# Zeros in TensorE's waits, four-head maxima, doubled stacks and operands in PSUM, in a decoder layer on one core

**Profile.** The page is one execution under the profiler, slowest core; times in us unless marked ns, Lnnn a source line. Parts: engine busy times, 40 slices in busy tenths (PEclk is TensorE's granted clock), DMA queues, the critical chain, the costliest instruction groups (busy, mean ns, idle before and its releaser), DMA issues.

```text
span 304.2 us, 4879 instructions
## 1 busy us (share of the span) xinstructions
PE 270.6 (89%) x1792; PEld 216.5 (71%) x1792; DVE 170.1 (56%) x377; ACT 177.1 (58%) x310; POOL 119.1 (39%) x132
## 2 busy tenths in 40 slices
PE   0969779996999887997878999999999999999995
PEld 0546557664677655876556888889888988898884
DVE  5683561585268782495823454946456642644463
ACT  3289438987987469896648893634536521413320
POOL 4698603685654733699556496002010000000000
PEclk9979989999999999798659999999999999999999
DMA  7970000000001100710000075000000069000002
GB/s 235 369 314 0 3 2 2 2 0 4 0 0 39 35 3 1 245 41 32 1 0 2 0 219 163 1 3 0 0 2 0 2 192 251 8 1 0 3 0 69
DMA packets 11879, 17.08 MB, mean 56 GB/s; under 512 B 1904, under 2 KB 8272, under 8 KB 11856
## 3 DMA queue, kind: packets, MB, share of 16 engines
q1 hardware_dynamic: 11856, 16.78, 17.4%
HBM read 15.63 MB, written 1.08 MB: 55 GB/s over the span
## 4 chain that ended last, share of the span: by engine, by line
PE 70%; ACT 8%; DVE 7%; POOL 5%; issue 5%; DMA 1%; SPq 1%; DVEq 0%; ACTq 0%; POOLq 0%
PE bank L745 28%; PE bank L842 13%; PE bank L758 8%; PE bank L775 5%; PE bank L886 4%; PE bank L752 3%; PE bank L790 3%; DVE negm L571 3%; PE bank L812 2%; PE bank L777 2%; PE bank L794 2%; ACT prob L500 1%; DMA mask_u<-mask 1%; ACT q_t L485 1%; DVE tail L636 1%
## 5 line engine op out<-in xcount | busy, mean ns | idle before, releaser
L392 POOL TENSOR_TENSOR prob_lo<-prob,prob_hi 128x1536 f16<-128x1536 f32 x16 | 49.7, 3108 | 26.5 <-ACT prob_hi L507 26.5
L745 PE MATMUL bank<-x_hi,w_hi 128*128 128x512 f32 x112 | 44.9, 401 | 0.0
L745 PE MATMUL bank<-x_hi,w_lo 128*128 128x512 f32 x112 | 44.2, 394 | 0.0
L745 PE MATMUL bank<-x_lo,w_hi 128*128 128x512 f32 x112 | 44.1, 394 | 0.0
L571 DVE TENSOR_REDUCE negm<-bank 128x2 f32<-128x256 f32 (+1 forms) x64 | 33.5, 554 | 15.2 <-PE bank L777 13.8
L542 ACT CAST h_hi<-h_c 128x512 fp32r<-128x512 f32 x28 | 17.3, 620 | 39.5 <-DVE h_c L722 31.5
L713 DVE TENSOR_TENSOR h_c<-bank,h_s 128x512 f32<-128x512 f32 x28 | 19.3, 689 | 33.1 <-PE bank L745 18.9
L775 PE MATMUL bank<-k_t,q_t 112*128 112x256 f32 x128 | 29.9, 336 | 5.3 <-DVE negm L571 3.4
L842 PE MATMUL bank<-w_hi,h_hi 128*128 128x256 f32 x112 | 32.8, 293 | 0.1
L500 ACT ACTIVATE prob<-bank 128x512 f32<-128x512 f32 x48 | 27.3, 598 | 8.5 <-PE bank L794 8.1
L842 PE MATMUL bank<-w_hi,h_lo 128*128 128x256 f32 x112 | 31.6, 282 | 0.0
(11 more groups left out here) (121 smaller groups left out, 574.2 us busy)
## 6 DMA issues: line engine op xcount, KB each, us to landing
w_raw<-w SPq DMA_DIRECT2D x3, 1792.0 KB, 10.0
comb_b<-comb_dram SPq DMA_DIRECT2D x8, 256.0 KB, 4.0
res<-x SPq DMA_DIRECT2D x4, 256.0 KB, 4.7
ctxt_s<-ctx_t SPq DMA_DIRECT2D x4, 256.0 KB, 4.2
ctx_s<-ctx SPq DMA_DIRECT2D x4, 256.0 KB, 4.5
out<-res SPq DMA_DIRECT2D x8, 128.0 KB, 1.8
comb_b<-comb_dram SPq DMA_DIRECT2D x4, 224.0 KB, 4.7
wqkv_s<-wqkv SPq DMA_DIRECT2D x1, 768.0 KB, 4.8
```

The source lines that it names most:

```text
L392: eng.tensor_tensor(prob_lo[:, b % 2], prob[:, b % 2], prob_hi[:, b % 2], ALU.subtract)\
L745: ins = pe.matmul(dst, a(k), c(k), start=(k == 0 and i == 0), stop=(k == kt - 1 and i == 2))
```

**Timings so far.**

| what the page and the trace show | value |
|---|---|
| TensorE matmul busy | 270.6 us, 89% |
| ScalarE busy | 177.1 us, 58% |
| VectorE busy | 170.1 us, 56% |
| GpSimd busy | 119.1 us, 39% |
| chain that ended last, TensorE's part | 70% |
| mean granted TensorE clock of the span | 0.959 |
| granted clock, 40 to 50 us | 0.83 |
| granted clock, 140 to 160 us | 0.66 |
| TensorE busy, 170 to 270 us | 99.93 of 100 us |
| first weight load of `up` | 165.2 us |

**Task.**

```python
x = x + attn(layernorm(x), Wqkv, Wo)            # RoPE, causal, softmax
x = x + xattn(layernorm(x), ctx_2048, mask)     # softmax over context rows
x = x + ffn(layernorm(x), gate_w, w1, w2, w3, sw1, sw2, sw3)
# ffn: E = 8 experts of I = 176, a shared expert of 352
probs = softmax(xf @ gate_w.T)
topk_p, topk_i = top_k(probs, 2)
comb = (one_hot(topk_i, E) * topk_p[..., None]).sum(axis=1)
h = silu(einsum("nc,eic->eni", xf, w1)) * einsum("nc,eic->eni", xf, w2)
y = einsum("enc,ne->nc", einsum("eni,eci->enc", h, w3), comb)
out = y + silu(xf @ sw1.T) * (xf @ sw2.T) @ sw3.T
```

**Modification.** Every row maximum of the first 128 queries now takes only the first 128 keys, four heads to a bank, so a batch has 12 such steps and not 16. `stk` has two buffers, and ScalarE fills it with two copies, the first of which releases GpSimd's first subtraction. The reciprocals `o_rec` and the gate's `g_exp`, `g_p` and `g_eq` move from SBUF to unused parts of PSUM banks; the gate's comparisons go over both token blocks in one instruction; the negation in `xs` is folded into its product. TensorE gets products of zeros (`early` into `ps_tail`, `late` into `ps_qk`): 16 ahead of all steps, then 30 in `early` and 27 in `late` steps. The order of all engines is another one; below it is TensorE's that is shown, up to `up.7`.

```diff
-FILLS = NT * PAIRS
+FILLS = PAIRS // 2 + PAIRS
...
     "PE": """
+        xt.0 qk.0 v.0 early.2 qk.1 early.3 xt.1 early.6 tr.0 tr.1 qk.2 tr.2 v.1 tr.3 tr.4 qk.3 tr.5 tr.6 early.3
+        tr.7 m.0 m.1 early.1 m.2 m.3 m.4 m.5 m.6 m.7 m.8 m.9 m.10 m.11 early.3 mt.0 early.2 xt.2 tr.8 tr.9 qk.4
+        tr.10 tr.11 s.0 s.1 v.2 tr.12 tr.13 s.2 qk.5 tr.14 tr.15 s.3 s.4 early.1 m.12 s.5 m.13 m.14 s.6 m.15 s.7
+        m.16 m.17 m.18 m.19 pv.0 m.20 m.21 s.8 s.9 m.22 s.10 m.23 early.2 pv.1 mt.1 s.11 tr.16 tr.17 early.2
+        pv.2 s.12 s.13 tr.18 early.2 tr.19 tr.20 tr.21 pv.3 tr.22 s.14 s.15 early.2 tr.23 early.1 ot.0 s.16 m.24
+        wo.0 s.17 s.18 m.25 s.19 m.26 pv.4 m.27 m.28 s.20 s.21 m.29 t2.0 s.22 m.30 xs.0 xt.3 s.23 m.31 m.32 pv.5
+        m.33 qk.6 m.34 m.35 pt.0 pv.6 ro.0 mt.2 qk.7 tr.24 tr.25 pv.7 s.24 tr.26 s.25 v.3 tr.27 t3.0 late.1
+        tr.28 lg.0 tr.29 tr.30 s.26 s.27 late.1 tr.31 late.2 s.28 ct.0 s.29 m.36 ot.1 m.37 m.38 wo.1 s.30 s.31
+        m.39 m.40 s.32 s.33 pv.8 s.34 m.41 m.42 late.3 m.43 m.44 m.45 t2.1 m.46 s.35 m.47 xs.1 mt.3 pv.9 late.6
+        pv.10 s.36 s.37 pt.1 s.38 s.39 ro.1 s.40 pv.11 s.41 s.42 late.2 s.43 late.8 s.44 late.2 t3.1 s.45 late.1
+        pv.12 lg.1 s.46 s.47 pv.13 late.1 up.0 ct.1 pv.14 ot.2 up.1 wo.2 pv.15 up.2 up.3 t2.2 dn.0 xs.2 up.4
+        pt.2 dn.1 up.5 ro.2 dn.2 dn.3 up.6 t3.2 up.7 lg.2 up.8 up.9 ct.2 dn.4 ot.3 dn.5 wo.3 dn.6 dn.7 up.10
+        t2.3 dn.8 xs.3 dn.9 dn.10 pt.3 up.11 ro.3 up.12 up.13 t3.3 dn.11 dn.12 lg.3 up.14 dn.13 ct.3 up.15 up.16
...
+        still = sb("still", [P, 512], BF16)
...
-        o_rec = sb("o_rec", [P, NT, H, 1])
...
-        stk = sa("stk", [P, 2 * H, SLOT], F32R)
+        stk = sa("stk", [P, 2, 2 * H, SLOT], F32R)
...
+        o_rec = ps_out[:, NT * G * 3 * VP:NT * G * 3 * VP + NT * H].rearrange("p (t h o) -> p t h o", t=NT, o=1)
...
+        g_exp, g_p = [ps_tail[:, i * NT * E:(i + 1) * NT * E].rearrange("p (t e) -> p t e", t=NT) for i in (1, 2)]
+        g_eq = ps_tail[:, 4 * NT * E:(4 + E) * NT * E].rearrange("p (t e f) -> p t e f", t=NT, e=E)
...
+            eng.memset(still[:], 0.0).then_inc(s["still_ok"], 1)
...
-                    eng.wait_ge(s["stk_hi"], n + 1)
-                    eng.tensor_tensor(stk[:, 0:H, DH:2 * DH], rot[:, n % 2, 0:H, :], stk[:, 0:H, 0:DH].bitcast(F32),
+                    eng.wait_ge(s["stk_hi"], 2 * n + 1)
+                    eng.tensor_tensor(stk[:, n % 2, 0:H, DH:2 * DH], rot[:, n % 2, 0:H, :], stk[:, n % 2, 0:H, 0:DH].bitcast(F32),
                                       ALU.subtract)
-                    eng.tensor_tensor(stk[:, H:2 * H, 2 * DH:3 * DH], rot[:, n % 2, H:2 * H, :],
-                                      stk[:, H:2 * H, 0:DH].bitcast(F32), ALU.subtract).then_inc(s["stk_lo"], 1)
+                    eng.wait_ge(s["stk_hi"], 2 * n + 2)
+                    eng.tensor_tensor(stk[:, n % 2, H:2 * H, 2 * DH:3 * DH], rot[:, n % 2, H:2 * H, :],
+                                      stk[:, n % 2, H:2 * H, 0:DH].bitcast(F32), ALU.subtract).then_inc(s["stk_lo"], 1)
...
-                    if n:
-                        act.wait_ge(s["st_ps"], 4 * n)
-                    act.copy(stk[:, :, 0:DH], rot[:, n % 2])
-                    act.copy(stk[:, 0:H, 2 * DH:3 * DH], rot[:, n % 2, 0:H, :])
-                    act.copy(stk[:, H:2 * H, DH:2 * DH], rot[:, n % 2, H:2 * H, :]).then_inc(s["stk_hi"], 1)
+                    if n >= 2:
+                        act.wait_ge(s["st_ps"], 4 * (n - 1))
+                    blocks = stk[:, n % 2, :, 0:KROWS].rearrange("p h (a d) -> p h a d", a=3)
+                    both = rot[:, n % 2, :, None, :].broadcast_to([P, 2 * H, 2, DH])
+                    act.copy(blocks[:, 0:H, 0::2], both[:, 0:H]).then_inc(s["stk_hi"], 1)
+                    act.copy(blocks[:, H:2 * H, 0:2], both[:, H:2 * H]).then_inc(s["stk_hi"], 1)
...
             def maxima(n):
 
-                t, j = divmod(n % FILLS, PAIRS)
+                f = n % FILLS
                 dve.wait_ge(s["sm_ps"], n + 1)
-                dve.tensor_reduce(negm[:, t, 2 * j:2 * j + 2],
-                                  ps_st[n % 2][:].rearrange("p (r k) -> p r k", r=2)[:, :, 0:P * (t + 1)],
-                                  AX.X, ALU.max, negate=True).then_inc(s["sm_max"], 1)
-
-            dve.memset(stk[:, :, KROWS:SLOT].bitcast(F32), 0.0)
+                if f < PAIRS // 2:
+                    maxes = negm[:, 0, 4 * f:4 * f + 4]
+                else:
+                    maxes = negm[:, 1, 2 * (f - PAIRS // 2):2 * (f - PAIRS // 2) + 2]
+                dve.tensor_reduce(maxes, ps_st[n % 2][:].rearrange("p (r k) -> p r k", r=maxes.shape[-1]), AX.X, ALU.max,
+                                  negate=True).then_inc(s["sm_max"], 1)
+
...
-                    link(dve.reciprocal(o_rec[:], o_sum[:, :, :, DH:VP]))
+                    link(dve.reciprocal(o_rec, o_sum[:, :, :, DH:VP]))
...
-                                                       C ** -0.5, -3e38, ALU.add, ALU.max, xs_max[:, t:t + 1])
-                    link(ins)
-                    dve.tensor_scalar(xs_neg[:], xs_max[:], -1.0, None, ALU.mult).then_inc(s["xs_ok"], 1)
+                                                       -C ** -0.5, 3e38, ALU.add, ALU.min, xs_neg[:, t:t + 1])
+                    ins.then_inc(s["xs_ok"], 1)
...
-                    link(dve.reciprocal(xs_rec[:], xs_sum[:]))
+                    link(dve.reciprocal(xs_rec[:, :, 0], xs_sum[:]))
                     dve.wait_ge(s["valid_ok"], 1)
-                    link(dve.tensor_scalar(xs_coef[:], xs_rec[:], valid[:, b:b + 1], None, ALU.mult))
+                    link(dve.tensor_scalar(xs_coef[:, :, 0], xs_rec[:, :, 0], valid[:, b:b + 1], None, ALU.mult))
...
-                    link(dve.tensor_reduce(g_sum[:], g_exp[:], AX.X, ALU.add))
+                    link(dve.tensor_reduce(g_sum[:], g_exp, AX.X, ALU.add))
                     link(dve.reciprocal(g_rec[:], g_sum[:]))
-                    link(dve.tensor_tensor(g_p[:], g_exp[:], g_rec[:, :, None].broadcast_to([P, NT, E]), ALU.mult))
-                    for t in range(NT):
-                        one = g_p[:, t, :, None].broadcast_to([P, E, E])
-                        other = g_p[:, t, None, :].broadcast_to([P, E, E])
-                        dve.tensor_tensor(g_gt[:, t], other, one, ALU.is_gt)
-                        ins = dve.tensor_tensor(g_eq[:, t], other, one, ALU.is_equal)
-                    link(ins)
-                    for t in range(NT):
-                        ins = dve.tensor_tensor(g_eq[:, t], g_eq[:, t], earlier[:], ALU.mult)
-                    link(ins)
-                    link(dve.tensor_tensor(g_gt[:], g_gt[:], g_eq[:], ALU.add))
+                    dve.tensor_tensor(g_one[:], g_exp, g_rec[:, :, None].broadcast_to([P, NT, E]), ALU.mult)
+                    link(dve.tensor_tensor(g_p, g_exp, g_rec[:, :, None].broadcast_to([P, NT, E]), ALU.mult))
+                    one = g_one[:, :, :, None].broadcast_to([P, NT, E, E])
+                    other = g_p[:, :, None, :].broadcast_to([P, NT, E, E])
+                    dve.tensor_tensor(g_gt[:], other, one, ALU.is_gt)
+                    link(dve.tensor_tensor(g_eq, other, one, ALU.is_equal))
+                    link(dve.tensor_tensor(g_eq, g_eq, earlier[:, None].broadcast_to([P, NT, E, E]), ALU.mult))
+                    link(dve.tensor_tensor(g_gt[:], g_gt[:], g_eq, ALU.add))
                     link(dve.tensor_reduce(g_rank[:], g_gt[:], AX.X, ALU.add))
-                    dve.scalar_tensor_tensor(out=comb[:], in0=g_rank[:], scalar=2.0, in1=g_p[:], op0=ALU.is_lt,
+                    dve.scalar_tensor_tensor(out=comb[:], in0=g_rank[:], scalar=2.0, in1=g_p, op0=ALU.is_lt,
...
-                t, j = divmod(f, PAIRS)
+                bank4 = ps_st[n % 2][:].rearrange("p (r k) -> p r k", r=4)
                 bank2 = ps_st[n % 2][:].rearrange("p (r k) -> p r k", r=2)
-                for r in range(2):
-                    pe.matmul(bank2[:, r], q_t[0:SHIFT, b % 2, j, r, t * P:(t + 1) * P], k_t[0:SHIFT, b % 2, j, :],
-                              start=(r == 0), stop=False, skip_group_check=True)
-                pe.matmul(bank2[:, :, t * P:(t + 1) * P], ident_b[:],
-                          causal_b[:, None, :].broadcast_to([P, 2, P]), start=False, stop=True,
-                          skip_group_check=True).then_inc(s["sm_ps"], 1)
+                if f < PAIRS // 2:
+                    for i in range(4):
+                        j = 2 * f + i // 2
+                        pe.matmul(bank4[:, i], q_t[0:SHIFT, b % 2, j, i % 2, 0:P], k_t[0:SHIFT, b % 2, j, 0:P],
+                                  start=(i == 0), stop=False, skip_group_check=True)
+                    pe.matmul(bank4, ident_b[:], causal_b[:, None, :].broadcast_to([P, 4, P]), start=False, stop=True,
+                              skip_group_check=True).then_inc(s["sm_ps"], 1)
+                else:
+                    j = f - PAIRS // 2
```

(104 more changed lines are left out.)

**Outcome.** The edit saved 4.1% of the run time.

The changed kernel took 292.82 us, the median of four runs (292.33 to 298.79), beside 304.86 us for the kernel before: a ratio of 0.9592, with a 95% interval of 0.9549 to 0.9634. The forecast was 294.5 us. The ratios given here compare fast runs alone, and where those of the kernel before reach down to 300.4 us, a ratio shows less of a gain than the medians of all runs.

The account below looks back on a forecast made before the run. TensorE was taken to bound the kernel, busy almost without a gap from 170 us on, with gains only ahead of that. Savings of 6 + 3 + 2.6 + 1.5 + 2 - 5 = 10 us gave 294.5 us, range 288 to 300.

Parts of the forecast that it names:

- the stall: On the chain, one product of o_sum and its reciprocals falls from 3.32 to 0.69 us with reciprocals in PSUM: 2.6 us saved.
- Clock: Zeros in TensorE's waits restore full clock: an estimated 6 us within 142.0 to 159.8 us, 3 from 20-25 and 40-50 us.
- Cost of the zeros: 57 products of zeros between real work are 14 us; waits before 165 us cover most, so 5 us are charged.
- Maxima: Per batch 12 reductions replace 16; with four handovers fewer, about 1.5 us saved in batch 0, where they are the chain.
- The 2 us forecast for later batches: In the batches after batch 0, shorter matmuls for the maxima save TensorE an estimated 2 us in all.

**Why the total was right and its largest term was not.**

The time was forecast as 294.5 us and came out as 292.8: faster, and within the range. Its terms were not all right.

**The main cause.** Two thirds of the gain come from the smaller parts of the change, without any zeros. With the four-head maxima, the two stacks and the operands in PSUM, in the old order and without zeros, the kernel took 297.07 us against 305.34: 8.3 of the 12 us. Two profiles show where this lead over the kernel before grew. The third batch's product of o_sum and its reciprocals started 4.6 us earlier (146.26 for 150.83) and ended 7.2 us earlier, as it took 0.69 us for 3.31, and the first `up` product started 8.4 us earlier. So 2.6 us are the stall; how the rest divides among the maxima, the second stack, the gate's shorter steps and the clock was not measured. The last 4.2 us come from the new order (297.9 to 293.7 us with all parts in), and that order needs the zeros: without them it took 304.6 us, as much as the kernel before. The order and the zeros have no share each that could be added up.

**Clock, forecast 9 us by products of zeros.** This is the step that failed. With 5 us of cost, the sum had the zeros gain 4 us by themselves. That the three stretches at reduced clock (20 to 25, 145 to 150 and 155 to 160 us) would go was right: the changed kernel ran them at 1.00. That the zeros would be what wins them was wrong for the old order, since zeros alone gave 306.6 us against 305.8, and the other parts alone already reached a mean clock of 0.986 (0.959 before). Zeros alone held the clock as well, at 0.981 or above, but at least a part of the time went into waits that they leave in place: in their profile a gate instruction of VectorE took 3.19 us for 0.29 behind one of GpSimd, and TensorE waited 4.6 us for its result. In the new order the zeros are worth more than forecast, 11 us (304.6 without them, 293.7 with them).

In the kernel before, the clock fell behind waits. These are the stretches of 5 us ahead of the two longest falls, with TensorE busy for 3.82 and 1.93 us; the clock falls within them and then stays at half, to 149.5 and 159.5 us:

```profile
140.00:145.00 5.00, 3.82 (x35) 3.51 (x36) 1.62 (x6) 2.72 (x5) 5.00 (x3) 0.74 0.02 7
150.00:155.00 5.00, 1.93 (x12) 1.29 (x9) 4.07 (x4) 2.25 (x5) 3.10 (x1) 0.76 0.01 2
```

Not every such stretch brought a fall: from 30 to 35 us TensorE was busy for 3.46 of 5 us, and the clock stayed at 1.00 there and in the 5 us behind. Taking waits away kept the mean clock up as well as filling them did.

What the clock is worth by itself no run isolates. The kernel before took 300.55 us in a run at a mean clock of 0.989, about 4 us under its runs at 0.969 (304.29 and 304.70), but 305.25 us in one at 0.980, so its runs differ in more than the clock. At nearly the same mean clock as its run of 300.55 us, the other parts alone took 297.07 us (on another chip), 3.5 less, and the changed kernel 292.87 us, 7.7 less.

**Cost of the zeros, forecast 5 us.** In the old order it shows only as 0.9 us (297.07 without and 297.92 with them, and 305.8 and 306.6 in the kernel before), which is little more than what medians of one kernel taken at different times differ by, though TensorE's busy time rose by 12 us, 6.5 of them ahead of all work. What the zeros won back in clock is in these 0.9 us. In the new order the cost could not be told from what they bring.

**The stall, forecast 2.6 us.** The mechanism was right, and so was the size at that place. In the kernel before, the product of o_sum with its reciprocals started at 150.83 us and ended at 154.14, right behind GpSimd's subtraction that ran from 150.50 to 153.60; in the changed kernel it takes 0.69 us in the middle of such a subtraction. What was missed is that gate instructions can be caught too. With these operands back in SBUF the changed kernel took 300.25 us, 6.5 more, of which 3.5 to 4 us are left where runs of the same mean clock are compared. One product took 1.67 us for 0.69, and one gate instruction 2.64 us for 0.17. In two profiles with the same granted clock up to 140 us, that of the changed kernel's run of 298.79 us and the one with SBUF operands, the spans were 297.3 and 300.8 us, so that 3.5 us is what the waits cost in those, with 3.5 us at half clock that came behind them.

**Maxima, forecast 1.5 us in batch 0.** Nearly right: in the kernel before, the first product for the maxima started at 31.48 us and the transposes behind the last reduction at 42.30, 10.82 us. With four heads to a bank, still in the old order and with zeros, it was 31.48 to 41.12, 9.64 us: 1.2 us less. The 2 us forecast for later batches were not measured by themselves, nor was the second stack.

**The order, no term in the forecast.** It moved the first `up` product of the changed kernel to 148.05 us, where the other parts in the old order had it at 156.8, and gave back 4.4 us behind that point, since the product with Wo and more transposes now stand there. That the total came out so close is in part luck. The terms other than the clock and the zeros were forecast at 6.1 us and those parts gave 8.3. The zeros were forecast at 4 us net and brought nothing in the old order, and it was the order, left out of the sum, that together with them brought 3.4 us more (297.1 to 293.7).
